# Cross-attention of the first layer by pairs of heads: half of the keys turned by VectorE squares and SBUF transfers

**Profile.** The page is one execution under the profiler, slowest core; times in us unless marked ns, Lnnn a source line. Parts: engine busy times, 40 slices in busy tenths (PEclk is TensorE's granted clock), DMA queues, the critical chain, the costliest instruction groups (busy, mean ns, idle before and its releaser), DMA issues.

```text
span 500.8 us, 8175 instructions
## 1 busy us (share of the span) xinstructions
PE 460.4 (92%) x3294; PEld 365.0 (73%) x3294; DVE 344.3 (69%) x558; ACT 269.1 (54%) x441; POOL 92.1 (18%) x78
## 2 busy tenths in 40 slices
PE   6887999999999999999999898689978999986896
PEld 4665888888888888888888764368456788864685
DVE  3697767767767767767756446661478999974474
ACT  3345565565565565565564325440017999982244
POOL 0273000000000000000001234610005756530023
PEclk9799999999999999999999989979999999998799
DMA  7800000000000000000093300049995000010000
GB/s 263 335 2 0 0 2 1 0 1 0 1 1 2 1 0 1 0 2 0 1 389 151 112 1 1 0 84 209 209 202 236 3 3 3 2 30 0 2 0 12
DMA packets 6693, 28.34 MB, mean 57 GB/s; under 512 B 1920, under 2 KB 3712, under 8 KB 4864
## 3 DMA queue, kind: packets, MB, share of 16 engines
q1 hardware_dynamic: 6656, 27.82, 18.6%
HBM read 19.30 MB, written 0.13 MB: 39 GB/s over the span
## 4 chain that ended last, share of the span: by engine, by line
PE 64%; DVE 14%; SPq 6%; issue 6%; ACT 5%; DMA 5%; POOL 0%; POOLq 0%; DVEq 0%; ACTq 0%
PE ps L530 11%; PE ps L546 6%; PE ps L548 6%; PE ps L547 6%; PE ps L512 6%; SPq L441 5%; PE ps L514 5%; PE ps L513 5%; DMA kstack<-k_lo 3%; PE ps L856 3%; PE ps L762 3%; PE ps L783 3%; DVE w_ring L1390 3%; DVE max L1235 2%; DMA ctxT_raw<-in_ctx_t 1%
## 5 line engine op out<-in xcount | busy, mean ns | idle before, releaser
L885 ACT ACTIVATE pT_hi<-ps 128x512 fp32r<-128x512 f32 x128 | 77.0, 602 | 91.7 <-PE ps L530 91.7
L1230 DVE TENSOR_TENSOR pT_lo<-ps,pT_hi 128x512 fp32r<-128x512 f32 x128 | 86.5, 689 | 41.3 <-ACT pT_hi L885 40.8
L1235 DVE TENSOR_REDUCE max<-ps 128x1 f32<-128x1024 f32 x64 | 78.3, 1223 | 26.8 <-PE ps L514 25.0
L929 ACT ACTIVATE probs<-ps,nmax 128x1024 f32<-128x1024 f32 x64 | 71.6, 1119 | 19.0 <-DVE nmax L1267 19.0
L530 PE MATMUL ps<-ident_sb,probs 128*128 128x128 f32 x512 | 76.9, 273 | 1.2 <-DVE pT_lo L1230 0.8
L530 PEld LDWEIGHTS ps<-ident_sb,probs 128*128 128x128 f32 x512 | 63.4, 141 | 18.1 <-DVE pT_lo L1230 1.5
L1390 DVE SCALAR_TENSOR_TENSOR w_ring<-ps,neg_nbias,cap 128x1024 f32<-128x1024 f32 x56 | 67.6, 1277 | 3.4 <-PE ps L762 3.4
L1057 ACT ACTIVATE p_ring<-w_ring,nbias_sb 128x1024 f32<-128x1024 f32 x56 | 62.2, 1146 | 1.5 <-DVE w_ring L1390 0.8
L512 PE MATMUL ps<-ctxT_hi,qk_hi 128*128 128x512 f32 x128 | 56.7, 443 | 4.8 <-ACT probs L929 3.4
L546 PE MATMUL ps<-pT_hi,ctx_hi 128*128 128x512 f32 x128 | 56.5, 441 | 0.0
L514 PE MATMUL ps<-ctxT_lo,qk_hi 128*128 128x512 f32 x128 | 51.4, 402 | 0.0
(11 more groups left out here) (207 smaller groups left out, 651.0 us busy)
## 6 DMA issues: line engine op xcount, KB each, us to landing
w_sb<-in_w SPq DMA_DIRECT2D x2, 2048.0 KB, 14.2
kstack<-k_hi SPq DMA_DIRECT2D x8, 512.0 KB, 10.0
kstack<-k_lo SPq DMA_DIRECT2D x8, 512.0 KB, 12.1
ctx_raw<-in_ctx_nat SPq DMA_DIRECT2D x2, 1024.0 KB, 13.0
ctxT_raw<-in_ctx_t SPq DMA_DIRECT2D x1, 2048.0 KB, 7.5
wg_sb<-in_wg SPq DMA_DIRECT2D x1, 1088.0 KB, 14.0
wu_sb<-in_wu SPq DMA_DIRECT2D x1, 1088.0 KB, 16.2
wd_sb<-in_wd SPq DMA_DIRECT2D x1, 1088.0 KB, 18.3
```

Source lines behind the costliest of these rows:

```text
L885: return nc.scalar.activation(dst, src, ACT.Copy)
L1230: v.tensor_tensor(pT_lo[:, n % 3, :], ps[:, turn_bank(n), :], pT_hi[:, n % 3, :], ALU.subtract).then_inc(lo_done, 1)
L1235: return v.tensor_reduce(max2[:, p:p + 1], ps[:, 2 * p:2 * p + 2, :], AX.XY, ALU.max)
```

**Old kernel.**

| what | value |
|---|---|
| time, median of 3 runs (lowest to highest) | 501.92 us (499.99 to 502.14) |
| profiled execution, own time | 502.57 us |
| its span | 500.8 us |
| mean granted TensorE clock | 0.973 of full speed |
| busy over the span: PE, PE weight loads | 460.4 us, 365.0 us |
| busy over the span: DVE, ACT, POOL | 344.3 us, 269.1 us, 92.1 us |
| 42 to 250 us: PE, DVE, ACT, POOL busy, of 208 | 205.7, 150.1, 124.6, 0.0 us |
| one rounding copy of 128x512 from PSUM (ACT) and its subtraction (DVE) | 602 ns, 689 ns |
| one maximum over 128x1024 (DVE), one exp of 128x1024 (ACT) | 1223 ns, 1119 ns |

**Task.**

```python
def _L0_xattn_ref(x1, x2, Wq, Wkv, Wo, bo):
    q = x1 @ Wq                       # x1: (2, 128, 128), Wq: (128, 1024)
    kv = x2 @ Wkv                     # x2 = ctx_1024: (2, 2048, 128)
    k, v = jnp.split(kv, 2, axis=-1)
    q, k, v = map(_split_heads, (q, k, v))              # 16 heads of 64
    attn = jnp.einsum('bhid,bhjd->bhij', q, k) * SCALE
    attn = jax.nn.softmax(attn, axis=-1)
    out = jnp.einsum('bhij,bhjd->bhid', attn, v)
    b, h, l, d = out.shape
    out = out.transpose(0, 2, 1, 3).reshape(b, l, h * d)
    return out @ Wo + bo
...
x = x + _L0_xattn_ref(_layernorm(x), ctx_1024, L0_xattn_Wq, L0_xattn_Wkv, L0_xattn_Wo, L0_xattn_bo)
x = x + _L0_attn_ref(...)             # latent self-attention
x = x + _L0_ffn_ref(...)              # 8 experts
x = x + _L1_xattn_ref(...)            # the same context, masked, squared relu
x = x + _L1_attn_ref(...)
x = x + _L1_ffn_ref(...)              # 16 experts and a shared one
```

**Modification.** The probabilities of a head are cut in two halves of 1024 keys. The second half (p_e) is turned by TensorE as before, now for a pair of heads: a bank holds two blocks of two heads. The first half (p_d) is written by ScalarE in another order of columns, turned by one VectorE transpose in 32x32 squares (square), and 16 transfers of 64 KB per pair, SBUF to SBUF, carry the squares to their rows (z_sq). From there ScalarE rounds a head's share (d_round, 128x1024), GpSimd subtracts (d_lo), and TensorE weighs with them. All weighing matmuls have 256 columns, two heads by 128 queries; the sums of a pair take half a bank. TensorE's share of turning starts four steps behind the scores (LEAD), the weighing of the transferred half five steps behind (LAG). The hi and lo parts of the context exist for one batch at a time: the second batch's transposed rows are loaded once the first's are split, its plain rows behind the third pair's transfers, and both are split at the change of batch. project_v takes only its own 64 columns of Wv for each head. turn_o and project_o of the first batch move in front of the last steps, and Wo is loaded late.

```diff
+        A = Arena(nc, probs_at, qk_at)
+        p_e = A.take("p_e", (P, 3, 2, HALF))
+        y_sq = A.take("y_sq", (P, 2, 2, HALF))
+        z_sq = A.take("z_sq", (P, 2, 2, 4, GRP))
+        p_d = A.take("p_d", (P, 2, HALF))
+        A = Arena(nc, qk_at, ctx_at)
+        ctxT_hi = A.take("ctxT_hi", (P, CTX), F32R)
+        ctxT_lo = A.take("ctxT_lo", (P, CTX), F32R)
+        raw_at = A.at
+        ctxT_raw = A.take("ctxT_raw", (P, CTX))
+        ctx_raw = A.take("ctx_raw", (P, CTX))
+        A = Arena(nc, raw_at, ctx_at)
+        wo0 = A.take("wo0_sb", (P, H // 2, D))
+        attn0T = A.take("attn0T", (P, B, H // 2, S))
+
+        A = Arena(nc, ctx_at, end)
+        ctx_hi = A.take("ctx_hi", (P, NBLK, D), F32R)
+        ctx_lo = A.take("ctx_lo", (P, NBLK, D), F32R)
+        eT_hi = A.take("eT_hi", (P, 3, 512), F32R)
+        eT_lo = A.take("eT_lo", (P, 3, 512), F32R)
+        dT_at = A.at
+        dT_hi = A.take("dT_hi", (P, 2, 1024), F32R)
+        dT_lo = A.take("dT_lo", (P, 2, 1024), F32R)
+        u_sb = A.take("u_sb", (P, 2 * S))
...
+        def e_row(k):
+
+            return EBLK + k
+
+        def z_chunk(m):
+
+            return z_sq[:, m // 2 % 2, :, :, :].rearrange("p h a (d t i) -> p d t (h a) i", d=2, t=4)[:, m % 2]
+
+        def d_ring(t, m):
+
+            return t[:, m % 2, :].rearrange("p (t g i) -> p t g i", t=4, g=8)
...
+        LEAD = 4
+        LAG = 5
+        NE = 4 * NPR
...
+            sp.wait_ge(splitT_lo, CH)
+            get(ctxT_raw[:], "ctx_t", "ctxT1", ins["ctx_t"][:, CTX:])
+            for pr in range(NPR):
+                sp.wait_ge(squared, 2 * pr + 2)
+                if pr >= 2:
+                    sp.wait_ge(d_lo, 2 * (pr - 1))
+                for c in range(4):
+                    for a in range(4):
+                        sp.dma_start(z_sq[32 * c:32 * c + 32, pr % 2, :, a, :],
+                                     y_sq[32 * a:32 * a + 32, pr % 2, :, GRP * c:GRP * c + GRP])\
+                            .then_inc(spread[pr % 2], 16)
+                if pr == 2:
+                    sp.wait_ge(split_lo, CH)
+                    get(ctx_raw[:], "ctx_nat", "ctx1", ins["ctx_nat"][:, NBLK:, :].rearrange("p k d -> p (k d)"))
+                if pr == NPR - 3:
+                    sp.wait_ge(splitT_lo, CH + 2)
+                    sp.wait_ge(splitT_pool, 2)
+                    sp.wait_ge(split_lo, 2 * CH)
+                    get(wo0[:], "wo0", "o0")
...
-            def scores(hs, c):
+            def scores(hs, p):
 
                 b, h = hs // H, hs % H
                 if hs >= 1:
-                    pe.wait_ge(exped, 2 * (hs - 1) + c // 2 + 1)
-                if hs == 0:
-                    pe.wait_ge(splitT_lo, c + 1)
-                if hs == H:
-                    pe.wait_ge(split_lo, 4 + c + 1)
-                cols = slice(b * CTX + c * 512, b * CTX + (c + 1) * 512)
-                mm(ps[:, c, :], qk_hi[:, h, b, :], ctxT_hi[:, cols], start=True, stop=False)
-                mm(ps[:, c, :], qk_lo[:, h, b, :], ctxT_hi[:, cols], start=False, stop=False)
-                last = mm(ps[:, c, :], qk_hi[:, h, b, :], ctxT_lo[:, cols], start=False, stop=True)
-                if c % 2:
-                    last.then_inc(scored, 1)
-
-            def turn_probs(n):
-
-                q, k = n // NBLK, n % NBLK
-                if k == 0:
-                    pe.wait_ge(exped, 2 * QUAD * (q + 1))
+                    pe.wait_ge(exped, 2 * (hs - 1) + p + 1)
+                for c in (2 * p, 2 * p + 1):
+                    if hs == 0:
+                        pe.wait_ge(splitT_lo, c + 1)
+                    if hs == H and p == 0:
+                        pe.wait_ge(splitT_lo, CH + c + 1)
+                    if hs == H and p == 1:
+                        pe.wait_ge(splitT_pool, c - 1)
+                    cols = slice(c * 512, (c + 1) * 512)
+                    mm(ps[:, c, :], qk_hi[:, h, b, :], ctxT_hi[:, cols], start=True, stop=False)
+                    mm(ps[:, c, :], qk_lo[:, h, b, :], ctxT_hi[:, cols], start=False, stop=False)
+                    last = mm(ps[:, c, :], qk_hi[:, h, b, :], ctxT_lo[:, cols], start=False, stop=True)
+                last.then_inc(scored, 1)
+
+            def turn(n):
+
+                pr, e = n // 4, n % 4
+                if e == 0:
+                    pe.wait_ge(exped, 4 * (pr + 1))
                 if n == 0:
-                    pe.wait_ge(q0_sb, QUAD)
-                if n >= TAIL + 4:
-                    pe.wait_ge(lo_done, n - 3)
-                elif 2 <= n < TAIL:
-                    pe.wait_ge(lo_done, n - 1)
-                for j in range(QUAD):
-                    last = nc.tensor.transpose(ps[:, turn_bank(n), j * S:(j + 1) * S],
-                                               probs[:, q % 2, j, k * P:(k + 1) * P], ident[:])
+                    pe.wait_ge(q0_sb, 4)
+                if n >= 2:
+                    pe.wait_ge(e_lo, n - 1)
+                for r in range(2):
+                    for j in range(2):
+                        last = nc.tensor.transpose(ps[:, 4 + n % 2, (2 * r + j) * S:(2 * r + j + 1) * S],
+                                                   p_e[:, pr % 3, j, (2 * e + r) * P:(2 * e + r + 1) * P], ident[:])
                 last.then_inc(turned, 1)
 
-            def weigh_ctx(n):
-
-                q, k = n // NBLK, n % NBLK
-                row = (q // QUAD) * NBLK + k
-                if k == 0 and q < 2:
-                    pe.wait_ge(qk_lo_done, H // 2 - 1 + q)
-                if k == 0 and q >= 2:
-                    pe.wait_ge(o_copied, q - 1)
-                if q % QUAD == 0 and k % 4 == 0:
-                    pe.wait_ge(split_lo, (0, 8)[q // QUAD] + k // 4 + 1)
-                pe.wait_ge(lo_done, n + 1)
-                acc = ps[:, 6 + q % 2, :]
-                mm(acc, ctx_hi[:, row, :], pT_hi[:, n % 3, :], start=(k == 0), stop=False)
-                mm(acc, ctx_hi[:, row, :], pT_lo[:, n % 3, :], start=False, stop=False)
-                mm(acc, ctx_lo[:, row, :], pT_hi[:, n % 3, :], start=False,
-                   stop=(k == NBLK - 1)).then_inc(pv_done, 1)
-                if n >= NBLK and k == 2:
-                    project_v(q - 1)
-
-            def project_v(q):
-
-                pe.wait_ge(u_copied, q + 1)
-                if q == 0:
-                    pe.wait_ge(load["vo0"], 32)
-                for j in range(QUAD):
-                    h = (q % QUAD) * QUAD + j // 2 * 2
-                    last = mm(ps[:, 6 + q % 2, j * P:(j + 1) * P], u_sb[:, j * S:(j + 1) * S],
-                              wv0[:, h * DH:(h + 2) * DH], start=True, stop=True)
+            def weigh(acc, row, hi_t, lo_t, start, stop):
+
+                mm(acc, ctx_hi[:, row, :], hi_t, start=start, stop=False)
+                mm(acc, ctx_hi[:, row, :], lo_t, start=False, stop=False)
+                return mm(acc, ctx_lo[:, row, :], hi_t, start=False, stop=stop)
+
+            def weigh_e(n):
+
+                pr, e = n // 4, n % 4
+                if e == 0 and pr < 2:
+                    pe.wait_ge(qk_lo_done, H // 2 - 1 + pr)
+                if e == 0 and pr >= 2:
+                    pe.wait_ge(o_copied, pr - 1)
+                if pr % 8 == 0 and e % 2 == 0:
+                    pe.wait_ge(split_lo, CH * (pr // 8) + e + 1)
+                pe.wait_ge(e_lo, n + 1)
+                for r in range(2):
+                    cols = slice(2 * S * r, 2 * S * (r + 1))
+                    last = weigh(ps[:, 6 + pr % 2, 0:2 * S], e_row(2 * e + r), eT_hi[:, n % 3, cols],
+                                 eT_lo[:, n % 3, cols], e == 0 and r == 0, False)
+                last.then_inc(pv_e, 1)
+
+            def weigh_d(m):
+
+                pr, d = m // 2, m % 2
+                if pr % 8 == 0:
+                    pe.wait_ge(split_lo, CH * (pr // 8) + 2 * d + 2)
+                pe.wait_ge(d_lo, m + 1)
+                for t in range(4):
+                    cols = slice(2 * S * t, 2 * S * (t + 1))
+                    last = weigh(ps[:, 6 + pr % 2, 0:2 * S], 4 * d + t, dT_hi[:, m % 2, cols],
+                                 dT_lo[:, m % 2, cols], False, d == 1 and t == 3)
+                last.then_inc(pv_d, 1)
+
+            def project_v(pr):
+
+                pe.wait_ge(u_copied, pr + 1)
+                if pr == 0:
+                    pe.wait_ge(load["v0"], 16)
+                for j in range(2):
+                    h = 2 * (pr % 8) + j
+                    last = mm(ps[:, 6 + pr % 2, j * DH:(j + 1) * DH], u_sb[:, j * S:(j + 1) * S],
+                              wv0[:, h * DH:(h + 1) * DH], start=True, stop=True)
                 last.then_inc(o_psum, 1)
+
+            def turn_o(b):
+
+                for t in range(H // 2):
+                    last = nc.tensor.transpose(ps[:, t // 4, (t % 4) * S:(t % 4 + 1) * S],
+                                               attn0[:, b, t * P:(t + 1) * P], ident[:])
+                last.then_inc(a0_turned, 1)
+
+            def project_o(b):
+
```

(279 more changed lines are left out.)

128 lines of the change are left out of this document (57 added, 71 removed).

**Outcome.** Faster: a run takes 2.8% less time than it did.

| what | before | after |
|---|---|---|
| time, median (lowest to highest) | 501.85 us (499.99 to 502.14, 4 runs) | 486.59 us (485.63 to 489.48, 4 runs) |
| ratio to before, 95% interval | | 0.9716 (0.9674 to 0.9757) |
| span of the profiled execution | 500.8 us | 484.3 us |
| busy over the span: PE | 460.4 us | 433.9 us |
| busy over the span: DVE, ACT, POOL | 344.3, 269.1, 92.1 us | 339.2, 273.8, 165.3 us |

A forecast was written before the change was run, and what follows sets the result against it. TensorE was taken to bound the kernel between the fifth head's scores and the last head's. Steps give back 15 us, splits and drain cost 6, the start wins 2: -11 us, so 491 us, range 479 to 506.

The forecast's parts named there:

- what the steps give back: Steps of the head loop: each falls from about 7.5 to about 7.0 us, so 28 steps give back 15 us.
- The step of 7.0 us: One head's step on TensorE: 7.5 us less 0.72 for transposes and 0.1 for project_v, plus 0.3 for narrower matmuls.
- The narrower weighing matmuls: TensorE, each step: twenty-four of 256 columns take 3.1 us against 2.8 for twelve of 512, 0.3 us added.
- The transposes: TensorE, each step: half of them removed, two groups of four at 0.36 us each, 0.72 us saved.
- Half of the work of project_v: TensorE, each step: about half of this work removed, an estimated 0.1 us saved.
- The new path: exp, e_round, d_round and GpSimd's subtraction: chain closes at about 6.7 us per step, under TensorE's 7.0; transfers have three steps.
- GpSimd's subtraction: GpSimd, each step: 1024 columns take 2.8 us, from 1.4 us for 512.
- the forecast's strongest case for a slower kernel: GpSimd's subtraction lasts 4.5 us or transfers land late; steps stay at 7.5 us or above, time 508 us; slower 0.18.
- level: VectorE, each step: one square transpose costs the same as the two subtractions of 0.69 us it replaces; no row timed it.
- Given back: 3 us at the change of batch: The second batch's splits now stand in the loop and cost about 3 us.
- Given back: 3 us in the drain: Pipeline's end: five steps instead of four drain, then turn_o and project_o of the last pair follow, about 3 us lost.
- The start: Start of the kernel: VectorE loses twelve casts of 0.9 us each, partly in its way, 2 us won.

**Why the prediction was right, and which of its terms were off.**

**The main cause.** The prediction said that TensorE bounds the first cross-attention and that the change gives back what half of the transposes cost there. That is what happened. The steady step fell from 7.53 to 6.73 us in the mean, and the 27 steps from step 4 to 30 are 16.3 us shorter, of 16.5 between the two spans. Leaving out half of the transposes in the kernel before, and nothing else, shortened the mean step to 6.97 us and the time to 485.4 us. Making every transpose of the changed kernel twice gave 505.5 us: all of the gain was lost, and 3.6 us more than the kernel before took. TensorE bounds both kernels in their steady steps: cutting the weighing matmuls of the kernel before in two, 0.08 us more of work per step by their starts, made every step 0.07 us longer. That the trial with half of the transposes and the changed kernel (486.6 us) come so close is chance: the change has the shorter step and pays 7 us at the change of batch and in the drain.

**The forecast** was 491 us, within 479 to 506, faster with 0.72; measured were 486.6 us, so the side was right and the gain larger than its 11 us (15.3). The term that was too small is what the steps give back: 15 us in the forecast, 20.1 in the traces (the 16.3 us and the 3.8 that the change of batch costs in the same stretch).

**The step of 7.0 us was mis-sized; it is 6.73.** The distances between the starts of TensorE's instructions show each term:
- The narrower weighing matmuls were priced at 0.3 us per step, from a group of eight matmuls of 256 columns in another stage that lasts 1.38 us with the modelled end of the last one. Cutting these matmuls to 256 columns in the kernel before cost 0.07 us per step (7.30 to 7.37). Their starts are 0.12 us apart, against 0.23 for 512 columns.
- The transposes were priced at the 0.36 us that a group of four lasts, 0.72 us for two groups. A group costs more, 0.44 us, because the first matmul behind it starts its successor 0.08 us late: 0.20 instead of 0.12 us at 256 columns, 0.31 instead of 0.23 at 512. Two groups are 0.88 us.
- Half of the work of project_v, 0.1 us per step, was counted as saved, and nothing was. Before, it lengthened every fourth step by 0.9 us (8.20 instead of 7.30). After, its two small matmuls stand in every second step and fill 0.37 us, and the first score matmul behind them starts its successor 0.08 us late. That is 0.45 us in two steps, 0.22 per step as before; the steps of 6.86 and 6.60 us share it.

The 0.31 us behind a group, in the kernel before (the group ends and the scores begin at 150.69 us), and project_v in the changed kernel:

```profile
151.00 0.40 PE L513 MATMUL ps<-ctxT_hi,qk_lo 128*128 128x512 f32 x1
```

```profile
193.27 0.56 PE L619 MATMUL ps<-wv_sb,u_sb 128*128 128x64 f32 x4
193.64 0.47 PE L558 MATMUL ps<-ctxT_hi,qk_hi 128*128 128x512 f32 x1
...
193.95 0.39 PE L559 MATMUL ps<-ctxT_hi,qk_lo 128*128 128x512 f32 x1
```

By these terms a step saves 0.88 - 0.07 = 0.81 us; 0.80 was measured. They also add up to the whole step in both kernels, with starts 0.231 us apart at 512 columns and 0.119 at 256: 24 x 0.231 + 4 x 0.44 + 0.9 / 4 = 7.53 us before and 12 x 0.231 + 24 x 0.119 + 2 x 0.44 + 0.45 / 2 = 6.73 us after. Nothing is left for waiting.

**Order is part of the gain.** With half of the transposes left out of the kernel before, TensorE's own work in each of a step's four slots (one turned bank each) fell by 0.22 us, 0.87 in a step, but the step only by 0.5 (7.30 to 6.79): the order of before spreads the scores over two slots, the maximum and the exp of them end at the step's end, and the next scores wait for exp. The changed kernel makes all scores at the head of the step; there exp of the first half runs from 184.75 to 185.86 us and the next scores begin at 186.78, 0.9 us later. This is read from the timeline; no kernel was run with the new order and the old transposes. Leaving out the second maximum as well shortened that trial's step only to 6.65 us, since the rounding copies in front of exp took over as the wait; it shows that exp and what precedes it limited that step, but not which order alone would free it.

**The new path stayed off the path, as forecast.** GpSimd's subtraction lasted 2.38 us where 2.8 was taken, and the forecast's strongest case for a slower kernel needed 4.5. In a steady pair of steps the subtraction ended 1.3 and 0.9 us before the first matmul that needs it. The transfers landed in 2.0 us each; one transfer per pair in place of sixteen left the steps at 6.59 and 6.86 us. VectorE's square transpose lasted 1.245 us against the 1.38 us of the two subtractions that it replaces, so "level" held.

The Trainium skill, "VectorE: DVE Perf Modes", section "The three transpose paths", says that VectorE turns only 32x32 blocks by itself. In this case's trace one such instruction takes 1.245 us for a head, and 16 transfers per pair finish the job; in the steady steps they are hidden.

**Given back: 3 us at the change of batch was 3.8.** Two steps last 9.10 and 8.19 us there instead of 6.85 and 6.60, and without the splits they do last 6.85 and 6.60. The prediction gave one sum for the splits; the trace shows how it is spent, as a wait of TensorE in the first of the two steps and a low granted clock in the second. From the timeline of the changed kernel:

```profile
117.46 2.40 POOL L1230 TENSOR_TENSOR dT_lo<-z_sq,dT_hi 128x1024 fp32r<-128x1024 f32 x1 [4.57 <-ACT dT_hi L949]
...
118.41 3.69 DVE L1342 TENSOR_TENSOR ctxT_lo<-ctxT_raw,ctxT_hi 128x512 fp32r<-128x512 f32 x2
...
119.82 3.41 POOL L1236 TENSOR_TENSOR ctxT_lo<-ctxT_raw,ctxT_hi 128x512 fp32r<-128x512 f32 x2
...
122.02 1.21 DVE L1364 TENSOR_REDUCE max<-ps 128x1 f32<-128x1024 f32 x1
...
124.78 0.71 PE L558 MATMUL ps<-ctxT_hi,qk_hi 128*128 128x512 f32 x1 [2.06 <-ACT p_d L1019]
```

The same subtraction, SBUF to SBUF, takes VectorE 0.68 us at the start of the kernel, where GpSimd is idle, and 1.78 and 2.00 us here, while GpSimd subtracts in SBUF too. So the second maximum begins at 122.02 us, 3.3 us later than in the kernel without the splits (118.69), and 2.4 us of this is what the two subtractions take beyond their lone durations. Exp follows, and TensorE waits 2.06 us. Eight matmuls of the following scores then start 0.43 us apart instead of 0.23, at a granted clock of 0.51 (124.8 to 128.3 us), which is 1.6 us of the 3.8. The Trainium skill, "SBUF — State Buffer", section "SBUF: two separate sides", says that GpSimd and VectorE lock a shared pair of ports for a whole instruction when VectorE has two inputs in SBUF. The trace agrees: each of VectorE's two ends 0.55 us behind an end on GpSimd (120.40 behind 119.86, 122.10 behind 121.55), as if most of its 0.68 us had run only then, and GpSimd's own two took 1.74 and 1.71 us instead of 1.27 alone. VectorE's maximum, which reads PSUM, ran at 1.22 us beside GpSimd in every step. That it is the lock, and not the splits' work alone, that costs the step is read from the trace; a kernel with the subtractions moved was not tried.

**Given back: 3 us in the drain was 3.2**, and the match is luck. The forecast took it from the fifth step and the last projections. With one transfer per pair the drain, from the start of step 31 to the last addition, lasted 36.25 us, 0.9 us less than before the change (37.14): as far as this trial shows, the fifth step and the projections cost nothing extra. In the changed kernel it lasts 40.36 us: the last pair's sixteen transfers take 10.8 us to issue (237.86 to 248.64 us) once GpSimd has freed their place, TensorE waits 3.08 us for what comes behind them, and then works at a lower granted clock. The kernel with one transfer per pair took 482.0 us.

**The start won 2.4 us, where 2 was taken.** Steps 0 to 3 last 26.44 us instead of 29.45, and the first scores come 0.65 us later in this execution. Before, four casts on VectorE, 3.6 us together, stood between a maximum and the next one in three of these steps. That their removal is the gain was not tried apart.

**The rest of the program, -1.06 us, was not forecast** and is a sum of small things. The projections behind the stage wait 1.8 us for weights, whose load shares the engines with 6 MB that now follow the last transfers, and the next transposes come 1.1 us later. Against it, eight matmuls that took 3.37 us at a low granted clock before (0.53 in the mean of 290 to 293 us) took 1.89 us. Together these leave about -0.3 us. Another 0.8 us is won some 185 us behind the stage, where the granted clock was 0.50 before (468.8 to 471 us) and 1.00 at the same place after; why the clock differs there stays open.

**What to carry to other kernels.**

When an engine bounds a loop, price what is removed by the distance between starts, the neighbours' included, and what is made narrower by the same distance in a steady stretch, not by a group's length with its tail. Look then at which chain ends last once that engine is faster: in the old order of the step, about 0.35 of the 0.88 us that the transposes freed went to waiting for exp. A long path over other engines (exp, square transpose, transfers, rounding, subtraction) cost nothing in the steady steps here, since it starts five steps ahead, but it came back at the pipeline's end; there, the issue of sixteen small transfers cost 4.1 us against one large one.

**What the runs showed of the hardware.**

- Matmuls of rounded float32 parts (fp32r) with 128x128 weights start 0.12 us apart at 256 columns and 0.23 us at 512. Halving the width of 12 matmuls per step cost 0.07 us, although it doubles the weight loads. Behind a group of four transposes, which lasts 0.36 us, the first matmul starts its successor 0.08 us later than the others do, at either width.
- After an idle stretch of 3.1 us, and 0.8 us of matmuls behind it, TensorE worked at the lower of its two clocks (1.2 of 2.4 GHz) for some 3.4 us (the granted clock was 0.66 in the mean of 254 to 259 us), matmuls of 256 columns 0.21 us apart; in the kernel whose wait at the same place was 0.55 us it did not. The length of a wait alone did not tell: in the changed kernel the granted clock was 0.51 behind one of 2.06 us (124.8 to 128.3 us) and 1.00 behind one of 2.14 us (47.6 to 51.0 us); before step 4 a wait of 1.5 us was followed by 1.00 in the kernel before and by 0.56 in the one with half of the transposes left out (3.2 us each).
- A VectorE subtraction of two 128x512 tiles in SBUF took 0.68 us alone and 1.78 and 2.00 us beside GpSimd subtractions in SBUF, which themselves went from 1.27 to 1.74 us.
- A transfer of 64 KB from SBUF to SBUF in 1 KB pieces occupies the issuing queue for 0.64 us, from one start to the next, and lands 2.0 us after its issue; one of 1 MB lands 4.6 us after it.
